# Ten of nineteen unrolled rounds of a macaron block put into a run-time loop of two rounds

### What does this kernel compute?

```python
x = x + 0.5 * ffn(layernorm(x))     # ffn: int4-quantised kernel, bias, and a rank-16 LoRA term
x = x + attn(layernorm(x))
x = x + 0.5 * ffn(layernorm(x))

def attn(x):                         # H = 16 heads of 64, latent of 32
    q = einsum('bld,dhk->blhk', x, Wq)
    latent = einsum('bld,dc->blc', x, Wkv_down)
    k = einsum('blc,chk->blhk', latent, Wk_up)
    v = einsum('blc,chk->blhk', latent, Wv_up)
    s = einsum('bqhd,bkhd->bhqk', q, k) / sqrt(64)        # causal mask
    y = einsum('bhqk,bkhd->bqhd', softmax(s), v)
    return einsum('bqhd,hdo->bqo', y, Wout)
```

### What was edited?

Rounds -2 to 1 and 12 to 16 stay unrolled. Rounds 2 to 11 become five iterations of a loop whose body has two rounds, one of each parity. Each engine has its own loop, with its own register for t, and there is no barrier between iterations. Inside the loop t is a run-time value, so that the values of the waits and the addresses of the transfers from and to memory depend on a register. The helper `wait_batch(eng, sem, t, off, per, k)` then waits for `t * per + (off * per + k)`.

```diff
+        LOOP_FROM, LOOP_TO = 2, B - 4
+
         def rounds(eng, one_round):
-            for t in range(-2, B + 1):
+            for t in range(-2, LOOP_FROM):
+                one_round(t, t % 2)
+            with eng.Fori(LOOP_FROM, LOOP_TO, 2) as t:
+                one_round(t, 0)
+                one_round(t + 1, 1)
+            for t in range(LOOP_TO, B + 1):
                 one_round(t, t % 2)
```

### Where does the old version spend its time?

One profiled execution on the slowest core, in us unless ns is written; L12 is line 12 of the kernel. 1 busy time (PEld: TensorE's weight loads), 2 busy tenths in 40 slices (PEclk: granted clock), 3 DMA queues, 4 the chain that ended last, 5 costly groups with the idle time before them and its releaser, 6 DMA issues. The chain is left out here.

```text
span 1156.0 us, 22533 instructions
## 1 busy us (share of the span) xinstructions
PE 1021.6 (88%) x7518; PEld 602.5 (52%) x7518; DVE 782.1 (68%) x2840; ACT 528.2 (46%) x1089; POOL 356.7 (31%) x527
## 2 busy tenths in 40 slices
PE   5758998999899898999999898999999898999983
PEld 3434555555555554555465554555465554555453
DVE  2257677678777877677777877777676877677412
ACT  0111455445445455445445455445445455454550
POOL 1010214224232424224232424224242424223332
PEclk9965798999999998999999998999999998999995
DMA  2052323231403223241403223241404223230000
GB/s 70 10 136 56 83 56 93 56 96 37 108 20 91 67 65 93 56 102 36 109 14 92 67 66 93 56 102 41 108 11 100 58 66 84 57 83 2 20 20 10
DMA packets 72437, 74.81 MB, mean 65 GB/s; under 512 B 8881, under 2 KB 46017, under 8 KB 72321
## 3 DMA queue, kind: packets, MB, share of 16 engines
q1 hardware_dynamic: 72320, 73.37, 27.0%
HBM read 9.90 MB, written 8.39 MB: 16 GB/s over the span
## 5 line engine op out<-in xcount | busy, mean ns | idle before, releaser
L744 DVE CUSTOM_DVE_ANT_0 bank<-bank,corner 128x128 f32<-128x128 f32 (+3 forms) x1024 | 486.8, 509 | 239.8 <-PE bank L558 233.4
L399 ACT ACTIVATE probs<-bank 128x512 f32<-128x512 f32 (+1 forms) x704 | 375.8, 557 | 490.7 <-PE bank L511 487.8
L558 PE MATMUL bank<-keys,q_stack 96*128 96x128 f32 (+3 forms) x1024 | 319.2, 361 | 36.2 <-DVE maxima L744 16.0
L511 PE MATMUL bank<-q_stack,keys 97*128 97x512 f32 (+3 forms) x1024 | 332.4, 384 | 19.8 <-ACT probs L399 19.5
L369 POOL TENSOR_SCALAR_AFFINE_SELECT probs<-probs 128x512 f32<-128x512 f32 x256 | 162.4, 635 | 566.9 <-ACT probs L399 566.8
L558 PEld LDWEIGHTS bank<-keys,q_stack 96*128 96x128 f32 x1024 | 189.1, 199 | 168.7 <-issue 106.5
L511 PEld LDWEIGHTS bank<-q_stack,keys 97*128 97x128 f32 x1024 | 175.6, 195 | 109.7 <-ACT probs L399 77.6
L525 PE MATMUL bank<-probs,lat 128*32 128x512 f32 (+3 forms) x2048 | 207.8, 479 | 0.3
L536 PE MATMUL bank<-probs,group_ones 128*32 128x512 f32 (+3 forms) x2048 | 193.4, 450 | 0.4 <-ACT den L428 0.4
L744 DVE DVE_READ_ACCUMULATOR2_ANT maxima<- 128x1 f32 x1024 | 143.5, 140 | 0.5
L536 PEld LDWEIGHTS bank<-probs,group_ones 128*32 128x32 f32 x2048 | 67.0, 114 | 89.3 <-issue 63.7
(11 more groups left out here) (98 smaller groups left out, 633.7 us busy)
## 6 DMA issues: line engine op xcount, KB each, us to landing
q_stack<-q_high SPq DMA_DIRECT2D x256, 128.0 KB, 2.4
q_stack<-q_low SPq DMA_DIRECT2D x128, 128.0 KB, 2.5
out_dram<-x SPq DMA_DIRECT2D x32, 256.0 KB, 2.3
x_in<-in_L_attn_x_bld_dram SPq DMA_DIRECT2D x16, 256.0 KB, 3.3
x_back<-out_dram SPq DMA_DIRECT2D x16, 256.0 KB, 3.2
keys<-keys_staged SPq DMA_DIRECT2D x16, 192.0 KB, 2.5
lat<-lat_staged SPq DMA_DIRECT2D x16, 64.0 KB, 1.9
wq_in<-in_L_attn_Wq_dram SPq DMA_DIRECT2D x1, 512.0 KB, 5.0
```

Of the source, the lines that this page charges most:

```text
L399: nc.scalar.activation(probs[s % BUFS][:, e:e + heads, 0:n], scores[u % 2][:, 0:heads * n].rearrange("p (e q) -> p e q", e=heads), ACT.Exp ...
L511: last = nc.tensor.matmul(scores[u % 2][:, i * n:(i + 1) * n], keys[par][:, j * P:(j + 1) * P], q_stack[par][:, g * HG + e + i, j * P:L], ...
L558: nc.tensor.matmul(bank[:, 0:P * (j + 1)], q_stack[1 - par][0:KS, h, j * P:(j + 1) * P], keys[1 - par][0:KS, 0:P * (j + 1)], start=True, s ...
L744: nc.vector.tensor_tensor_reduce(out=bank, in0=bank, in1=corner[:, L - n:], scale=1.0, scalar=MASKED, op0=ALU.add, op1=ALU.max, accum_out= ...
```

### What were the times without the change?

| | |
|---|---|
| median of 3 runs | 1156.42 us (1156.12 to 1157.72) |
| the profiled execution | 1157.72 us, span 1156.0 us |
| instructions in the profile | 22533 |
| PE busy (matmul) | 1021.6 us, 88% of the span |
| DVE busy | 782.1 us, 68% |
| ACT busy | 528.2 us, 46% |
| POOL busy | 356.7 us, 31% |
| mean granted TensorE clock | 0.932 |

### Did it help?

Change in run time: +0.97%.

With the loop the kernel takes 1168.36 us (median, 1168.0 to 1170.01), against 1157.07 us in the runs of the kernel before that stood beside it: 11.3 us more, a ratio of 1.0097 with a 95% interval of 1.0077 to 1.0116. It is slower, by about 1%. The profiled execution took 1170.21 us, 12.5 us more than the profiled one of the kernel before.

The account below looks back on a forecast made before the run. The prediction took PE to bound the ten changed rounds and added to 1156 us 13 us for four jumps and 10 us for register operations, giving 1179 us, with a range of 1160 to 1215 us.

Parts of the forecast that it names:

- the fetch at the jumps: At each engine's four backward jumps the body's start is fetched again; 2.2 to 3 us a jump for PE, 13 us with the added us.
- the register term: PE's waits in the loop: some 190 register operations a round at 51 ns, 9.7 us; a tenth charged, 10 us in all.
- That PE bounds the rounds: In the ten changed rounds PE is busy 61.18 of 66 us, so holding up its stream adds time almost one for one.
- The premise: Weight loads' idle time ending by issue (106.5, 63.7 and 30.6 us) was taken as PE already waiting in part for its sequencer.
- The added us for engines whose stalls don't overlap: At each jump, one us added for what does not overlap of ACT's and DVE's nearly simultaneous jumps, giving 3.3 us a jump.
- The way to a faster kernel that it named: Loop entry and jumps hide behind queued work, shorter code relieves issue waits by 0.3 us a round: 1153 us; chance of faster 0.05.

### Why the prediction had the direction right and its sum too high

The main cause: at each of the four backward jumps PE and DVE run out of instructions until the start of the loop's body has been fetched again, and this holds PE, which bounds the kernel. PE's taken branch lasts 3.6 to 4.0 us, and DVE idles 2.1 to 2.8 us behind its own. With a prefetch hint for the loop's closing branch, and nothing else changed, PE's branch took 0.34 us and the kernel 1148.1 us in place of 1168.4 us. That is more than the loss: the granted clock rose as well, to 0.943 to 0.946, from 0.924 to 0.931 with the loop alone and 0.929 to 0.936 before. With the ten rounds in a loop body that runs once, so with all register operations and no jump, it took 1156.2 us against 1158.0 us before. With one jump in place of four it took 1160.2 us against 1156.1 us.

The prediction was slower by 22.6 us, at 1179 us (1160 to 1215); measured were 11.3 us, 1168.4 us. The direction and the cause it put first, the fetch at the jumps, were right; the total is half of the forecast because the register term was not there. Point by point:

- That PE bounds the rounds, and that what holds up its stream shows almost one for one: right in kind. PE had 41.1 us of idle time over the 3,800 matmuls of the looped rounds and 48.4 us with the loop.
- A jump's fetch of 2.2 to 3 us, with one us added for ACT and DVE, taken as 3.3 us, near the low end of its own 3.2 to 4 us, so 13 us for four: right in size, since the whole loss was 11.3 us and the same matmuls took 13.6 us longer in the profiled executions, and not in its parts. That the sum comes so near is in part luck. PE's branch waits longer (3.9 us), of which queued matmuls cover about one, and 1.8 us of the rest fall where PE used to wait for DVE anyway: around the first jump PE idled 4.4 us in place of 1.8. ACT does not stall at all; its branch takes 0.045 us and it goes on at once. Over four jumps the idle time grew by only 7.3 us.
- Not in the prediction: the clock. In the profiled execution it is at 1.2 GHz for 10.2 us behind PE's stall, where it was for 3.4 us behind the shorter wait at this place before. Over the looped rounds that is 61 us in place of 44 us, and the same matmuls took 6.2 us longer, of which about 3.3 us are the clock's, a quarter of the stretch's 13.6 us. In three of the four other executions the mean clock was 0.931, as in the kernel before, and they took 1168.0 to 1168.5 us, so the loss does not need the clock. How they divide into idle and busy time is not known, as they were not profiled.
- The 10 us for the register operations is the term that was wrong. The prediction took 190 a round at 51 ns for PE; the trace has 95 plain ones a round at 32 ns, and weight loads waited no longer for issue (106.3 us against 106.5 on the costliest line, in the kernel with the registers and no jump). The kernel with the same operations and no jump ran at 0.999 of the kernel before (0.9978 to 1.0003). They run while queued matmuls do. The premise was misread too: the weight loads' idle time by issue is not idle time of PE, whose matmuls ran meanwhile, so it did not show a sequencer that held PE back.
- The added us for engines whose stalls don't overlap is wrong too. The loop on PE alone gave 1171.0 us, on DVE alone 1168.3 us, on all but PE 1170.4 us, on all 1168.4 us. Either stall is enough and the two don't add, since PE's and DVE's fall in the same 5 us ahead of the point where PE needs DVE's xn, the normalised x. To mend PE alone would not have given the time back: with PE unrolled and all others looped the kernel still took 1170.4 us.
- The way to a faster kernel that it named, relief of the issue waits down to 1153 us, is not what happened, though the loop with the prefetch hint is faster: 1148.1 us. There issue waits were as before (109.5 us on the costliest line), and the clock was at 1.2 GHz for 24 us of the looped rounds in place of 44. Even this kernel still had one stall of 3.04 us on PE, just behind the loop's end, with 10.2 us at 1.2 GHz behind it.

Which engines stall fits their bodies. Between two branches the trace has 2,084 records on PE, 650 on DVE, 316 on ACT, 163 on POOL and 138 on SP; the first two stall and the other three don't. The Trainium skill, "Runtime: NRT & Kernel Launch", section on instruction fetch mechanics, gives 2048 instructions of instruction memory for PE and 512 for the other engines, and says that a taken branch whose target is outside the current window of two pages waits for a fetch. Against these sizes PE is over by 36 and DVE by 138, if a record is taken as one instruction, and the traces agree on all five engines. A shorter body was not tried, so where the limit lies is not shown.

What stays open is why the clock drops at fewer places in the kernel with the hint, which seems to make most of its lead of 9 to 10 us over the unrolled kernel (over the looped rounds 5.7 us of the 6.7 us less are busy time of the same matmuls). One wait of 1.84 us for xn became 0.75 and 0.33 us behind a jump, and no drop followed; but elsewhere in that kernel a wait of 1.74 us had no drop behind it either.

### What carries over to other kernels?

A run-time loop without barriers costs at its backward jumps, not in the registers for its waits: here about 3 us a jump, from the engines whose body is long. Look for a taken branch of some us, or for an engine idle by "issue" right behind a short branch record, on every engine that the bottleneck waits for, and hint all of them, since mending one alone gave nothing back here. Look behind the loop's end too, where the hint brought a new stall. And compare the granted clock of all executions before a part of the time is put down to it: the profiled one can differ from the rest.

### What did the runs show of the hardware?

- A taken backward branch lasted 3.6 to 4.0 us on PE's sequencer. On DVE the record said 0.06 us, and the stall stood behind it as 2.7 to 2.8 us of idle time by issue at the first jump. With the hint they were 0.34 us on PE, and no such idle time on DVE.
- With the hint the branch out of the loop was followed by 3.04 us of idle time on PE, which the loop without the hint did not have.
- PE's register operations of 32 ns, 95 a round, had no cost that could be measured (ratio 0.999, 0.9978 to 1.0003) although PE was busy 92% of the time.
- Behind PE's stall of 2.85 and 1.57 us the clock was at 1.2 GHz for 10.2 us. Over four jumps, in the profiled executions, idle time grew by 7.3 us and the busy time of the same matmuls by 6.2 us, about 3.3 us of it by the clock.
- The same 3,800 matmuls took PE 492.1 us of busy time with 44 us at 1.2 GHz, 498.4 us with 61 us (496.5 us with 61 us where DVE alone had the loop), and 486.4 us with 24 us: 0.26 to 0.37 us more busy time for each us more at that level, other causes included.
